# Layer-1 heads of a two-layer transformer: row padding, the mask of the maxima on VectorE, another split of banks and buffers

## The chip, the cores and the metric

One core of a Trainium2 chip runs the whole program. The metric is device time in microseconds (us) of one execution; less is better. Three timed executions of the kernel before gave 3681.0, 3689.97 (the median) and 3692.78 us.

## The reference, cut to what matters

Eight sequences of 512 tokens by 128 features pass two layers, each with adaptive layernorm, attention and a feed-forward part. The change touches only the attention of layer 1, which has 8 heads with two score maps each, so 16 maps with 8 features per key:

```python
q = (x @ Wq.T).reshape(B, S, 2 * H, hd).transpose(0, 2, 1, 3) * scaling   # hd = 8, 2H = 16
k = (x @ Wk.T).reshape(B, S, 2 * H, hd).transpose(0, 2, 1, 3)
v = (x @ Wv.T).reshape(B, S, H, 2 * hd).transpose(0, 2, 1, 3)
attn = softmax(einsum('bhqd,bhkd->bhqk', q, k) + causal)                  # causal: -inf above the diagonal
attn = attn.reshape(B, H, 2, S, S)
o = einsum('bhqk,bhkd->bhqd', attn[:, :, 0] - lam * attn[:, :, 1], v)
```

The subtraction with lam, the norm of o and what follows are done in the next stage (the tail), from numerators and denominators that this stage stores.

## The kernel before, in words

The program has six stages with a barrier between them: setup, projections, layer-0 heads, layer-0 feed-forward part with the layer-1 projections, layer-1 heads, tail. Within a stage each engine runs its own queue in order, and the queues meet at semaphores, most of them counters that only grow (`Count`; `at(value)` is the value to wait for). There is no planner: the order of each queue is written out in the stage's functions.

The layer-1 heads work in 32 groups (8 sequences by 4 groups of GH = 4 score maps). Every q and k is split into three bf16 parts, and six products of parts are stacked along the contraction, so a score is a matmul over KC = 48 rows (6 parts by 8 features). q_h1 and k_h1 have KM + GH = 68 rows; rows 48 to 63 are zero, rows 64 to 67 carry the negated row maxima (in q_h1) and a one-hot of the map (in k_h1), so that the second score matmul, over all 68 rows, gives the score less its row's maximum.

A group has three parts, each in 16 units (4 maps by 4 blocks of 128).

- *Max units* (`max_unit`, L1732 and L1734): queries of one block in the partitions, keys up to the diagonal in 128, 256, 384 or 512 columns. A second matmul adds the causal mask to the diagonal block (128 columns, identity times `mask_low`). VectorE reduces each unit to a row maximum (`row_maxima`, L1807) from one of four PSUM banks. Then `negatives` copies the 16 maxima into `max_pad1` (L1813), TensorE turns them with four matmuls (`turn_maxima`, L1742), VectorE negates them (L1816) and writes them into rows 64 to 67 of q_h1 (L1820).
- *Exp units* (`exp_unit`, L1753 and L1755): keys of block jb in the partitions, queries from that block on in 512, 384, 256 or 128 columns, over 68 rows, and a mask matmul. ScalarE takes the exponential (L1868) from one of two PSUM banks into a probability buffer, one of two by the parity of jb.
- *Values* (`values`, L1765): for each jb four float32 matmuls (two instructions each), one map to each 32 output partitions of the bank `out_bank`. VectorE copies the finished sums out (`sums`, L1826), SyncE stores them.

TensorE's queue interleaves the exp units of group g with the max units of group g + 1: at step s it issues two max units (s even) or one (s odd) as long as there are any, then exp unit s. The last values call of the group before stands after s = 1, the others after s = 5, 9 and 13, the turn of the maxima after s = 11. SyncE loads q, k and values four groups ahead.

Of the kernel before, what the change touches and what calls it, by code (L numbers as in the profile page):

```python
# [26 lines left out]
F32 = mybir.dt.float32  # L27
# [5 lines left out]
P = 128  # L33
# [31 lines left out]
def build(nc, a, out):  # L65
    with ExitStack() as ctx:
# [80 lines left out]
        def barrier(eng, k):  # L147
# [15 lines left out]
        S_DVE = ["eps", "ones", "bias_u", "bias_v", "bias_sh", "identb", "masks", "pe_hi", "pe_lo", "silu_1p", "silu_r", "silu",  # L163
                 "mods", "plus_ca", "plus_cb", "sign", "abs", "mag", "gate", "lam_p1", "lam_p2", "lam_s1", "lam_s2",
                 "lam_d", "lam_o", "lam_abs", "lam_max", "lam_s", "lam_sq", "lam_ns", "lam_thr", "lam_eps", "lam_cols", "wp1", "wr1", "wp2", "wr2", "wp3"]
        S_ACT = ["silu_exp", "lam_e1", "lam_e2"]
# [38 lines left out]
        def setup_v(v):  # L205
# [1463 lines left out]
        k_h1 = [sb(f"k_h1{i}", [KM + GH, GH, S], BF16, h1_scope) for i in range(H1_BUFS)]  # L1669
# [53 lines left out]
        def h1_t(pe):  # L1723
            def max_unit(n, k, r, m):

                h, ib = m // NB, m % NB
                dst = bank[EXP_BANKS + m % MAX_BANKS]
                if m == 0:
                    pe.wait_ge(h1_loaded[k].sem, h1_loaded[k].at(48 * (r + 1)))
                pe.wait_ge(h1_max_used.sem, h1_max_used.at(UNITS * n + m - MAX_BANKS + 1))  # L1730
                i0, w = ib * P, (ib + 1) * P
                nc.tensor.matmul(dst[:, 0:w], q_h1[k][0:KC, h, i0:w], k_h1[k][0:KC, h, 0:w], start=True, stop=False,  # L1732
                                 skip_group_check=True)
                nc.tensor.matmul(dst[:, i0:w], identb[:, :], mask_low, start=False, stop=True,  # L1734
                                 skip_group_check=True).then_inc(h1_max_ready.sem, 1)

            def turn_maxima(n):

                pe.wait_ge(h1_padded.sem, h1_padded.at(n + 1))
                pe.wait_ge(h1_negated.sem, h1_negated.at(n))  # L1740
                for ib in range(NB):
                    mm = nc.tensor.matmul(bank[6][:, ib * P:(ib + 1) * P], max_pad1[:, ib, :], identb[:, :],  # L1742
                                          start=True, stop=True)
                mm.then_inc(h1_turned.sem, 1)

            def exp_unit(g, k, u):

                jb, h = u // GH, u % GH
                dst, j0 = bank[u % EXP_BANKS], (u // GH) * P
                if u == 0:  # L1750
                    pe.wait_ge(h1_neg_max.sem, h1_neg_max.at(g + 1))
                pe.wait_ge(h1_exp_used.sem, h1_exp_used.at(UNITS * g + u - EXP_BANKS + 1))
                nc.tensor.matmul(dst[:, j0:S], k_h1[k][:, h, j0:j0 + P], q_h1[k][:, h, j0:S], start=True, stop=False,  # L1753
                                 skip_group_check=True)
                nc.tensor.matmul(dst[:, j0:j0 + P], identb[:, :], mask_t_low, start=False, stop=True,  # L1755
                                 skip_group_check=True).then_inc(h1_exp_ready.sem, 1)

            def values(g, k, jb):

                pe.wait_ge(h1_exp_used.sem, h1_exp_used.at(UNITS * g + GH * (jb + 1)))  # L1760
                if jb == 0:
                    pe.wait_ge(h1_copied.sem, h1_copied.at(g))
                j0 = jb * P
                for h in range(GH):
                    mm = nc.tensor.matmul(out_bank[32 * h:32 * h + 32, j0:S], val_h1[k][:, jb, h, :],  # L1765
                                          prob_h1[jb % 2][:, h, j0:S], start=(jb == 0), stop=(jb == NB - 1),
                                          skip_group_check=True)
# [32 lines left out]
        def h1_v(v):  # L1800
            ve = nc.vector

            def row_maxima(n, h):
                for ib in range(NB):
                    m = h * NB + ib
                    v.wait_ge(h1_max_ready.sem, h1_max_ready.at(UNITS * n + m + 1))
                    ve.tensor_reduce(row_max1[:, h, ib:ib + 1], bank[EXP_BANKS + m % MAX_BANKS][:, 0:(ib + 1) * P], AX_X,  # L1807
                                     ALU.max).then_inc(h1_max_used.sem, 1)

            def negatives(n, k):  # L1810

                v.wait_ge(h1_max_used.sem, h1_max_used.at(UNITS * (n + 1)))
                ve.tensor_copy(max_pad1[:, :, KM:KM + GH].rearrange("p t h -> p h t"), row_max1[:, :, :]).then_inc(h1_padded.sem, 1)  # L1813
                v.wait_ge(h1_turned.sem, h1_turned.at(n + 1))
                v.wait_ge(h1_neg_max.sem, h1_neg_max.at(n))
                ve.tensor_scalar(neg_max1[KM:KM + GH, :], bank[6][KM:KM + GH, :], -1.0, None,  # L1816
                                 ALU.mult).then_inc(h1_negated.sem, 1)
                v.wait_ge(h1_negated.sem, h1_negated.at(n + 1))
                v.wait_ge(h1_exp_ready.sem, h1_exp_ready.at(UNITS * (n - 1) + 1))
                ve.tensor_copy(q_h1[k][KM:KM + GH, :, :], neg_max1[KM:KM + GH, :].unsqueeze(1).broadcast_to([GH, GH, S])  # L1820
                               ).then_inc(h1_neg_max.sem, 1)

            def sums(g):
                v.wait_ge(h1_pv_done.sem, h1_pv_done.at(NB * (g + 1)))
                v.wait_ge(h1_stored.sem, h1_stored.at(16 * g))
                ve.tensor_copy(out_sb1[:, :], out_bank[:, :]).then_inc(h1_copied.sem, 1)  # L1826

            def group(g, k, r, first=False):
                ahead = following(g, k, r)
                if ahead is not None:  # L1830
                    row_maxima(ahead[0], 0)
                if not first:
                    sums(g - 1)
# [25 lines left out]
            sums(NG - 1)  # L1859

        def h1_a(act):
            with act.Fori(0, NG) as g:
                for u in range(UNITS):
                    jb, h = u // GH, u % GH
                    if h == 0:
                        act.wait_ge(h1_pv_done.sem, h1_pv_done.at(NB * g + jb - 1))
                    act.wait_ge(h1_exp_ready.sem, h1_exp_ready.at(UNITS * g + u + 1))
                    nc.scalar.activation(prob_h1[jb % 2][:, h, jb * P:S], bank[u % EXP_BANKS][:, jb * P:S], ACT.Exp,  # L1868
                                         scale=SCALE).then_inc(h1_exp_used.sem, 1)

        tail_scope = ExitStack()

# [449 lines left out]
```

## Time and profile before

| | |
|---|---|
| timed executions, us | 3681.0, 3689.97, 3692.78 |
| profiled execution, its span, us | 3691.4 |
| TensorE busy over the span | 3055.5 us, 83% |
| VectorE, ScalarE, GpSimd busy | 52%, 30%, 25% |
| DMA | 180.45 MB, mean 49 GB/s |
| layer-1 heads | from about 2767 to 3463 us |

The profile is of one execution, and all durations below come from it; the page gives no time of it beside the span, which lies 1.4 us above the median of the timed ones. Engines are PE (TensorE matmuls), PEld (its weight loads), DVE (VectorE), ACT (ScalarE), POOL (GpSimd) and SP (SyncE). A stage is read from windows (busy time and granted clock of a stretch), from the waits in it and from its timeline. The recorded end of a matmul is modelled, so the distance from one start to the next says more than a matmul's own duration.

### The profile page before, as it was taken

What the parts mean: (1) busy time and instruction counts of PE and PEld (TensorE: products, weight loads), DVE (VectorE), ACT (ScalarE), POOL (GpSimd) and SP (SyncE); (2) the same over time, 40 slices, a digit from 0 to 9 for tenths busy, and PEclk for the clock granted to TensorE, in tenths of its full rate; (3) what the DMA queues carried; (4) which work ended last, traced back from release to release, by engine and by line L of the source; (5) the groups of instructions that cost most, each with busy time, mean ns of one, the idle gap of its engine ahead of it and who ended that gap; (6) DMA issues with size and microseconds to landing.
All of it is one profiled execution on the core that took longest, in us unless ns stands there. A gap on an engine that the chain in (4) does not pass through costs nothing. (4 is left out here: it accounts for less than half of the span.)

```text
span 3691.4 us, 55069 instructions
## 1 busy us (share of the span) xinstructions
PE 3055.5 (83%) x18970; PEld 1401.0 (38%) x18970; DVE 1931.2 (52%) x2921; ACT 1091.6 (30%) x1923; POOL 917.4 (25%) x749
## 2 busy tenths in 40 slices
PE   3543999999999999999967777877839999999666
PEld 1221455555555555555533233333313333333122
DVE  3543344444444444444427888888854444444464
ACT  2220222222222222222224444444412333333344
POOL 2332333333222233333303444444530000000000
PEclk9665899999999999999978889888965555555588
DMA  4432111111111111111101111222112111111121
GB/s 142 148 142 71 25 28 28 28 28 28 25 24 21 28 28 28 28 28 28 25 22 39 61 64 57 70 70 70 67 60 47 41 43 46 40 40 43 49 63 34
DMA packets 113722, 180.45 MB, mean 49 GB/s; under 512 B 21436, under 2 KB 63942, under 8 KB 112262
## 3 DMA queue, kind: packets, MB, share of 16 engines
q1 hardware_dynamic: 113542, 177.70, 17.3%
q8 instruction: 156, 2.56, 0.3%
q14 instruction: 24, 0.20, 0.0%
HBM read 101.32 MB, written 76.20 MB: 48 GB/s over the span
## 5 line engine op out<-in xcount | busy, mean ns | idle before, releaser
L1078 ACT ACTIVATE prob<-exp 128x512 f32<-128x512 f32 x512 | 305.8, 597 | 1256.0 <-PE exp L930 1256.0
L1005 DVE TENSOR_REDUCE row_max<-max 128x1 f32<-128x512 f32 x512 | 354.2, 692 | 509.0 <-PE max L891 508.4
L1052 POOL TENSOR_TENSOR a_full<-rot_c,rot_s 128x512 f32<-128x512 f32 x128 | 162.1, 1266 | 1080.6 <-DVE rot_s L997 1080.6
L1868 ACT ACTIVATE prob_h<-exp 128x256 f32<-128x256 f32 (+3 forms) x512 | 218.0, 438 | 517.9 <-PE exp L1755 517.8
L1564 PE MATMUL max<-hid_hi,down_hi 128*128 128x512 bf16 x320 | 149.2, 466 | 139.9 <-POOL hid_lo L1447 139.6
L1807 DVE TENSOR_REDUCE row_max<-max 128x1 f32<-128x384 f32 (+1 forms) x256 | 160.0, 625 | 199.7 <-PE max L1734 199.7
L997 DVE TENSOR_TENSOR rot_c<-max,rot_cos 128x512 f32<-128x512 f32 x128 | 88.6, 692 | 334.9 <-PE max L866 314.0
L921 PE MATMUL exp<-a_lo,pe_hi 128*128 128x256 bf16 (+3 forms) x896 | 263.7, 294 | 0.0
L921 PE MATMUL exp<-a_hi,pe_hi 128*128 128x256 bf16 (+3 forms) x896 | 261.8, 295 | 0.0
L921 PE MATMUL exp<-a_hi,pe_lo 128*128 128x256 bf16 (+3 forms) x896 | 261.6, 296 | 0.0
L1447 POOL TENSOR_TENSOR hid_lo<-hid,hid_hi 128x512 bf16<-128x512 f32 x160 | 207.1, 1296 | 211.3 <-DVE hid_hi L1328 211.3
L1331 DVE TENSOR_TENSOR hid_lo<-hid,hid_hi 128x512 bf16<-128x512 f32 x160 | 243.2, 1520 | 5.5
L1753 PE MATMUL exp<-q_h,k_h 68*128 68x256 bf16 (+3 forms) x512 | 231.7, 472 | 1.2 <-ACT prob_h L1868 0.7
L925 PE MATMUL exp<-qs,ks 65*128 65x512 bf16 x512 | 202.7, 396 | 10.9 <-DMA nm_d<-neg_max 10.8
L883 PE MATMUL max<-ks,qs 48*128 48x512 bf16 x512 | 202.2, 395 | 6.8 <-DVE rot_c L997 3.0
L1328 DVE CAST hid_hi<-hid 128x512 bf16<-128x512 f32 x320 | 187.8, 625 | 19.5 <-ACT hid L1489 19.4
L1807 DVE TENSOR_REDUCE row_max<-expdiag 128x1 f32<-128x128 f32 (+1 forms) x256 | 91.2, 357 | 142.7 <-PE expdiag L1734 141.4
L1765 PE MATMUL outsum<-prob_h,val_h 128*32 128x512 f32 (+3 forms) x1024 | 165.5, 739 | 0.4 <-ACT prob_h L1868 0.4
L866 PE MATMUL max<-qvs,wps 48*128 48x512 bf16 x256 | 91.0, 439 | 88.5 <-DMA wps<-ws_d 51.0
L1056 POOL TENSOR_TENSOR a_hi<-rot_c,rot_s 128x512 bf16<-128x512 f32 x128 | 162.2, 1267 | 3.9 <-PE exp L930 3.9
L889 PE MATMUL max<-pe_hi,a_hi 128*128 128x128 bf16 (+3 forms) x512 | 155.9, 305 | 0.0
L1755 PE MATMUL exp<-masks,identb 128*128 128x128 bf16 x512 | 154.4, 314 | 0.0
(305 smaller groups left out, 6691.3 us busy)
## 6 DMA issues: line engine op xcount, KB each, us to landing
vx_d<-vx SPq DMA_DIRECT2D x16, 1024.0 KB, 4.9
o_d<-out_sb SPq DMA_DIRECT2D x64, 256.0 KB, 2.1
w_all<-w_d SPq DMA_DIRECT2D x8, 2048.0 KB, 7.2
qs_d<-part_q SPq DMA_DIRECT2D x96, 128.0 KB
ks_d<-part_k SPq DMA_DIRECT2D x96, 128.0 KB
val<-vx_d SPq DMA_DIRECT2D x32, 256.0 KB, 3.3
val_h<-vx_d SPq DMA_DIRECT2D x32, 256.0 KB, 3.8
qv_d<-part_qv SPq DMA_DIRECT2D x48, 128.0 KB
```

The source lines that it names most:

```text
L883: nc.tensor.matmul(dst[:, :], q_blk, ks[par][0:KC, h, :], start=True, stop=False, skip_group_check=True)
L921: mm = nc.tensor.matmul(out_ap, pe_part[:, table + j0:table + j0 + P], a_part[par][:, h, cols], start=False, stop=False, skip_group_check= ...
L925: nc.tensor.matmul(dst[:, :], k_blk, qs[par][:, h, :], start=True, stop=False, skip_group_check=True)
L1005: nc.vector.tensor_reduce(row_max[:, h, ib:ib + 1], max_bank[item % 2][:, :], AX_X, ALU.max).then_inc(max_used.sem, 1)
L1078: nc.scalar.activation(prob[jb % 2][:, h, :], exp_bank[u % 2][:, :], ACT.Exp, scale=SCALE).then_inc(exp_used.sem, 1)
L1328: ve.tensor_copy(hid_hi[i % 2][:, c, :], hid[i % 2][:, c, :]).then_inc(hid_split_v.sem, 1)
L1331: ve.tensor_tensor(hid_lo[i % 2][:, c, :], hid[i % 2][:, c, :], hid_hi[i % 2][:, c, :], ALU.subtract).then_inc(hid_split_v.sem, 1)
L1447: nc.gpsimd.tensor_tensor(hid_lo[i % 2][:, c, :], hid[i % 2][:, c, :], hid_hi[i % 2][:, c, :], ALU.subtract).then_inc(hid_split_g.sem, 1)
L1753: nc.tensor.matmul(dst[:, j0:S], k_h1[k][:, h, j0:j0 + P], q_h1[k][:, h, j0:S], start=True, stop=False, skip_group_check=True)
L1765: mm = nc.tensor.matmul(out_bank[32 * h:32 * h + 32, j0:S], val_h1[k][:, jb, h, :], prob_h1[jb % 2][:, h, j0:S], start=(jb == 0), stop=(jb ...
L1807: ve.tensor_reduce(row_max1[:, h, ib:ib + 1], bank[EXP_BANKS + m % MAX_BANKS][:, 0:(ib + 1) * P], AX_X, ALU.max).then_inc(h1_max_used.sem, 1)
L1868: nc.scalar.activation(prob_h1[jb % 2][:, h, jb * P:S], bank[u % EXP_BANKS][:, jb * P:S], ACT.Exp, scale=SCALE).then_inc(h1_exp_used.sem, 1)
```

## The change

Rows: KP = 96 takes the place of KM = 64 in this stage, so q_h1, k_h1 and neg_max1 have 100 rows; the loads still fill 48, the rows from 48 to 95 are zero, the maxima stand in rows 96 to 99. Max units contract over 96 rows, exp units over 100. The mask matmul of the max units is gone; a bf16 tile `mask_tail` (384 zero columns, then the 128 of `mask_low`), made by two operations in the setup, is added by VectorE in the instruction that takes the maximum. Four banks go to exp units, three to max units; the turn uses the ring's bank after the last max unit. A probability buffer stands for each jb. The copy of the sums moves from VectorE to ScalarE, ahead of exp unit 6 of the next group. The values calls stand one step later. Cut to its core:

```diff
+            vec_e.memset(mask_tail[:, 0:S - P], 0.0).then_inc(setup_dve, 1)
+            vec_e.tensor_copy(mask_tail[:, S - P:S], masks_f[:, 2 * P:3 * P]).then_inc(setup_dve, 1)
...
-        EXP_BANKS = 2
-        MAX_BANKS = 4
+        EXP_BANKS = 4
+        MAX_BANKS = 3
+        KP = 2 * KC
-        q_h1 = [sb(f"q_h1{i}", [KM + GH, GH, S], BF16, h1_scope) for i in range(H1_BUFS)]
+        q_h1 = [sb(f"q_h1{i}", [KP + GH, GH, S], BF16, h1_scope) for i in range(H1_BUFS)]
...
-        prob_h1 = [sb(f"prob_h1{i}", [P, GH, S], F32, h1_scope) for i in range(2)]
+        prob_h1 = [sb(f"prob_h1{i}", [P, GH, S - i * P], F32, h1_scope) for i in range(NB)]
+        junk_h1 = [sb(f"junk_h1{i}", [P, S], BF16, h1_scope) for i in range(MAX_BANKS)]
...
+        exp_ring1, max_ring1 = bank[0:4], bank[4:7]
+        turn_bank1 = max_ring1[UNITS % MAX_BANKS]
+        def due_at(queue, count, value):
+            due = count.at(value)
+            if isinstance(due, int):
+                return due
+            reg = queue.alloc_register()
+            queue.reg_mov(reg, due)
+            return queue.snap(reg)
...
-                pe.wait_ge(h1_max_used.sem, h1_max_used.at(UNITS * n + m - MAX_BANKS + 1))
+                if m == 1:
+                    pe.wait_ge(h1_negated.sem, h1_negated.at(n))
+                else:
+                    pe.wait_ge(h1_max_used.sem, h1_max_used.at(UNITS * n + (m - 2 if m > 2 else -m // 2)))
-                nc.tensor.matmul(dst[:, 0:w], q_h1[k][0:KC, h, i0:w], k_h1[k][0:KC, h, 0:w], start=True, stop=False,
-                                 skip_group_check=True)
-                nc.tensor.matmul(dst[:, i0:w], identb[:, :], mask_low, start=False, stop=True,
-                                 skip_group_check=True).then_inc(h1_max_ready.sem, 1)
+                nc.tensor.matmul(dst[:, 0:w], q_h1[k][0:KP, h, i0:w], k_h1[k][0:KP, h, 0:w], start=True, stop=True
+                                 ).then_inc(h1_max_ready.sem, 1)
...
-                    if s == 1 and not first:
+                    if s == 2 and not first:
                         values(g - 1, (k - 1) % H1_BUFS, NB - 1)
-                    if s % GH == 1 and s > GH:
+                    if s % GH == 2 and s > GH:
                         values(g, k, s // GH - 1)
...
-                    v.wait_ge(h1_max_ready.sem, h1_max_ready.at(UNITS * n + m + 1))
-                    ve.tensor_reduce(row_max1[:, h, ib:ib + 1], bank[EXP_BANKS + m % MAX_BANKS][:, 0:(ib + 1) * P], AX_X,
-                                     ALU.max).then_inc(h1_max_used.sem, 1)
+                    due = due_at(v, h1_max_ready, UNITS * n + m + 1)
+                    v.wait_ge(h1_init, H1_INIT)
+                    v.wait_ge(h1_max_ready.sem, due)
+                    ve.tensor_tensor_reduce(out=junk_h1[m % MAX_BANKS][:, 0:w], in0=src[:, 0:w], in1=mask_tail[:, S - w:S],
+                                            scale=1.0, scalar=-3.0e38, op0=ALU.add, op1=ALU.max,
+                                            accum_out=row_max1[:, h, ib:ib + 1]).then_inc(h1_max_used.sem, 1)
...
-            def sums(g):
-                v.wait_ge(h1_pv_done.sem, h1_pv_done.at(NB * (g + 1)))
-                v.wait_ge(h1_stored.sem, h1_stored.at(16 * g))
-                ve.tensor_copy(out_sb1[:, :], out_bank[:, :]).then_inc(h1_copied.sem, 1)
...
+            def sums(g):
+                act.wait_ge(h1_pv_done.sem, h1_pv_done.at(NB * (g + 1)))
+                act.wait_ge(h1_stored.sem, h1_stored.at(16 * g))
+                nc.scalar.copy(out_sb1[:, :], out_bank[:, :]).then_inc(h1_copied.sem, 1)
+            def group(g, first=False):
                 for u in range(UNITS):
                     jb, h = u // GH, u % GH
+                    if u == 6 and not first:
+                        sums(g - 1)
                     if h == 0:
-                        act.wait_ge(h1_pv_done.sem, h1_pv_done.at(NB * g + jb - 1))
+                        act.wait_ge(h1_pv_done.sem, h1_pv_done.at(NB * (g - 1) + jb + 1))
```

## Rows read from the trace of the kernel before

**Rows 1.** The page's part 2, the granted TensorE clock in 40 slices.

```profile
PEclk9665899999999999999978889888965555555588
```

**Rows 2.** Windows: stretch, us, busy of PE, PEld, DVE, ACT, POOL; clock, DMA share, GB/s.

```profile
200.00:1700.00 1500.00, 1358.89 (x11231) 719.81 (x11231) 621.37 (x949) 331.00 (x577) 446.60 (x377) 0.91 0.15 36
3000.00:3300.00 300.00, 294.57 (x1395) 96.88 (x1394) 138.21 (x279) 95.22 (x224) 0.00 (x0) 0.50 0.18 43
3500.00:3690.00 190.00, 121.42 (x247) 47.88 (x246) 110.76 (x130) 90.52 (x126) 0.00 (x0) 0.87 0.16 49
```

**Rows 3.** Waits, 2780 to 3445 us: who waited for whom, total us, times, longest.

```profile
ACT prob_h L1868 <- PE exp L1755: 509.6, 401, 56.1
```

**Rows 4.** Timeline: start us, us, engine, line, operation; first and last turn, last copy.

```profile
2778.45 0.61 PE L1742 MATMUL maxdiag<-identb,max_pad 128*128 128x128 bf16 x4 [1.03 <-DVE max_pad L1813]
...
3445.15 0.61 PE L1742 MATMUL maxdiag<-identb,max_pad 128*128 128x128 bf16 x4 [0.39 <-DVE max_pad L1813]
...
3461.90 0.69 DVE L1826 COPY out_sb<-outsum 128x512 f32<-128x512 f32 x1 [11.35 <-PE outsum L1765]
```

**Rows 5.** Timeline of TensorE and its weight loads, one max unit and one exp unit.

```profile
3110.54 0.10 PEld L1732 LDWEIGHTS expdiag<-k_h,q_h 48*128 48x128 bf16 x1 [0.41 <-issue]
3110.54 0.29 PE L1732 MATMUL expdiag<-k_h,q_h 48*128 48x128 bf16 x1
3110.76 0.29 PE L1734 MATMUL expdiag<-masks,identb 128*128 128x128 bf16 x1
...
3110.84 0.15 PEld L1755 LDWEIGHTS exp<-masks,identb 128*128 128x128 bf16 x1
...
3111.16 0.31 PE L1755 MATMUL exp<-masks,identb 128*128 128x128 bf16 x1
3111.41 1.08 PE L1765 MATMUL outsum<-prob_h,val_h 128*32 128x512 f32 x4
```

**Rows 6.** Layer 0's heads: a window at half clock, values calls at full.

```profile
376.00:399.00 23.00, 23.00 (x101) 10.03 (x100) 7.23 (x11) 3.64 (x7) 13.10 (x11) 0.50 0.24 42
...
589.27 1.06 PE L948 MATMUL outsum<-prob,val 128*32 128x512 f32 x8
590.16 0.40 PE L952 MATMUL outsum<-prob_diag,val 128*32 128x128 f32 x8
```

**Rows 7.** Groups by line: busy us, mean ns of one, idle before and its releasers.

```profile
L1807 DVE TENSOR_REDUCE row_max<-max 128x1 f32<-128x384 f32 (+1 forms) x256 | 160.0, 625 | 199.7 <-PE max L1734 199.7
L1807 DVE TENSOR_REDUCE row_max<-expdiag 128x1 f32<-128x128 f32 (+1 forms) x256 | 91.2, 357 | 142.7 <-PE expdiag L1734 141.4
...
L1978 DVE SCALAR_TENSOR_TENSOR diff<-num,lam_cols,num 128x512 f32<-128x512 f32 x8 | 6.0, 752 | 0.5
...
L1005 DVE TENSOR_REDUCE row_max<-max 128x1 f32<-128x512 f32 x512 | 354.2, 692 | 509.0 <-PE max L891 508.4
...
L997 DVE TENSOR_TENSOR rot_s<-max,rot_sin 128x512 f32<-128x512 f32 x128 | 87.1, 681 | 0.0
...
L1868 ACT ACTIVATE prob_h<-exp 128x256 f32<-128x256 f32 (+3 forms) x512 | 218.0, 438 | 517.9 <-PE exp L1755 517.8
```

**Rows 8.** Timeline of VectorE, the end of the first group's maxima and the next.

```profile
2775.66 0.80 DVE L1807 TENSOR_REDUCE row_max<-expdiag 128x1 f32<-128x128 f32 x2
...
2778.18 0.21 DVE L1813 CAST max_pad<-row_max 128x16 bf16<-128x16 f32 x1
2779.09 0.69 DVE L1816 TENSOR_SCALAR neg_max<-maxdiag 4x512 bf16<-4x512 f32 x1 [0.70 <-PE maxdiag L1742]
2779.81 0.68 DVE L1820 COPY q_h<-neg_max 4x2048 bf16<-4x2048 bf16 x1
2780.53 0.62 DVE L1807 TENSOR_REDUCE row_max<-expdiag 128x1 f32<-128x128 f32 x2
```

**Rows 9.** Groups by line, two operations of other stages.

```profile
L2075 ACT COPY out_tok<-max 128x512 f32<-128x512 f32 x8 | 4.5, 569 | 2.9 <-PE max L2143 2.9
...
L1967 DVE RECIPROCAL rec<-den 128x512 f32<-128x512 f32 x16 | 53.5, 3346 | 28.1 <-DMA den<-o_d 28.1
```

More of the change, by code:

```diff
@@ L100, in build @@
         corner_t, corner = masks[:, 4 * P:4 * P + 1], masks[:, 4 * P + 1:4 * P + 2]
+        mask_tail = sb("mask_tail", [P, S], BF16)
         mean_w = sb("mean_w", [P, P])
@@ L162, in build @@
         setup_store = sem("setup_store")
-        S_DVE = ["eps", "ones", "bias_u", "bias_v", "bias_sh", "identb", "masks", "pe_hi", "pe_lo", "silu_1p", "silu_r", "silu",
+        S_DVE = ["eps", "ones", "bias_u", "bias_v", "bias_sh", "identb", "masks", "tail_zero", "tail", "pe_hi", "pe_lo", "silu_1p", "silu_r", "silu",
                  "mods", "plus_ca", "plus_cb", "sign", "abs", "mag", "gate", "lam_p1", "lam_p2", "lam_s1", "lam_s2",
@@ L1664, in build @@
         H1_BUFS = 4
-        EXP_BANKS = 2
-        MAX_BANKS = 4
+        EXP_BANKS = 4
+        MAX_BANKS = 3
+        KP = 2 * KC
         h1_scope = ExitStack()
-        q_h1 = [sb(f"q_h1{i}", [KM + GH, GH, S], BF16, h1_scope) for i in range(H1_BUFS)]
-        k_h1 = [sb(f"k_h1{i}", [KM + GH, GH, S], BF16, h1_scope) for i in range(H1_BUFS)]
+        q_h1 = [sb(f"q_h1{i}", [KP + GH, GH, S], BF16, h1_scope) for i in range(H1_BUFS)]
+        k_h1 = [sb(f"k_h1{i}", [KP + GH, GH, S], BF16, h1_scope) for i in range(H1_BUFS)]
         val_h1 = [sb(f"val_h1{i}", [P, NB, GH, 32], F32, h1_scope) for i in range(H1_BUFS)]
-        prob_h1 = [sb(f"prob_h1{i}", [P, GH, S], F32, h1_scope) for i in range(2)]
+        prob_h1 = [sb(f"prob_h1{i}", [P, GH, S - i * P], F32, h1_scope) for i in range(NB)]
+        junk_h1 = [sb(f"junk_h1{i}", [P, S], BF16, h1_scope) for i in range(MAX_BANKS)]
         row_max1 = sb("row_max1", [P, GH, NB], F32, h1_scope)
         max_pad1 = sb("max_pad1", [P, NB, P], BF16, h1_scope)
-        neg_max1 = sb("neg_max1", [KM + GH, S], BF16, h1_scope)
+        neg_max1 = sb("neg_max1", [KP + GH, S], BF16, h1_scope)
         out_sb1 = sb("out_sb1", [P, S], F32, h1_scope)
@@ L1726, in max_unit @@
                 h, ib = m // NB, m % NB
[L1727 removed]
+                dst = max_ring1[m % MAX_BANKS]
                 if m == 0:
                     pe.wait_ge(h1_loaded[k].sem, h1_loaded[k].at(48 * (r + 1)))
[L1730 removed]
+                if m == 1:
+                    pe.wait_ge(h1_negated.sem, h1_negated.at(n))
+                else:
+                    pe.wait_ge(h1_max_used.sem, h1_max_used.at(UNITS * n + (m - 2 if m > 2 else -m // 2)))
                 i0, w = ib * P, (ib + 1) * P
[L1732 to L1735 removed]
+                nc.tensor.matmul(dst[:, 0:w], q_h1[k][0:KP, h, i0:w], k_h1[k][0:KP, h, 0:w], start=True, stop=True
+                                 ).then_inc(h1_max_ready.sem, 1)
             def turn_maxima(n):
                 pe.wait_ge(h1_padded.sem, h1_padded.at(n + 1))
[L1740 removed]
                 for ib in range(NB):
[L1742 removed]
+                    mm = nc.tensor.matmul(turn_bank1[:, ib * P:(ib + 1) * P], max_pad1[:, ib, :], identb[:, :],
                                           start=True, stop=True)
@@ L1748, in exp_unit @@
                 jb, h = u // GH, u % GH
-                dst, j0 = bank[u % EXP_BANKS], (u // GH) * P
+                dst, j0 = exp_ring1[u % EXP_BANKS], (u // GH) * P
                 if u == 0:
@@ L1765, in values @@
                     mm = nc.tensor.matmul(out_bank[32 * h:32 * h + 32, j0:S], val_h1[k][:, jb, h, :],
-                                          prob_h1[jb % 2][:, h, j0:S], start=(jb == 0), stop=(jb == NB - 1),
+                                          prob_h1[jb][:, h, :], start=(jb == 0), stop=(jb == NB - 1),
                                           skip_group_check=True)
@@ L1831, in group @@
                     row_maxima(ahead[0], 0)
-                if not first:
-                    sums(g - 1)
                 if ahead is not None:
@@ L1858, in h1_v @@
                 group(H1_BUFS * r + k, k, r)
-            sums(NG - 1)
         def h1_a(act):
-            with act.Fori(0, NG) as g:
+            def sums(g):
[3 more added lines that the diff above has]
+            def group(g, first=False):
                 for u in range(UNITS):
                     jb, h = u // GH, u % GH
+                    if u == 6 and not first:
+                        sums(g - 1)
                     if h == 0:
-                        act.wait_ge(h1_pv_done.sem, h1_pv_done.at(NB * g + jb - 1))
+                        act.wait_ge(h1_pv_done.sem, h1_pv_done.at(NB * (g - 1) + jb + 1))
                     act.wait_ge(h1_exp_ready.sem, h1_exp_ready.at(UNITS * g + u + 1))
-                    nc.scalar.activation(prob_h1[jb % 2][:, h, jb * P:S], bank[u % EXP_BANKS][:, jb * P:S], ACT.Exp,
+                    nc.scalar.activation(prob_h1[jb][:, h, :], exp_ring1[u % EXP_BANKS][:, jb * P:S], ACT.Exp,
                                          scale=SCALE).then_inc(h1_exp_used.sem, 1)
+            group(0, first=True)
+            with act.Fori(1, NG) as g:
+                group(g)
+            sums(NG - 1)
         tail_scope = ExitStack()
```

11 lines of the change are left out of this document (6 added, 5 removed).

## The prediction

> **What bounds the kernel now.** I read the page's clock line first, then engine time by stretch, then the waits of the stretch that the change touches, then its timeline. The clock line shows TensorE at half speed in the slices of the layer-1 heads [rows 1]; the reader should see that 0.50 is the lower of its two levels, 1.2 GHz, and that the neighbours stand at 0.87 to 0.91 [rows 2]. In the heads TensorE is busy 294.57 of 300 us, VectorE 138.21, ScalarE 95.22, GpSimd not at all [rows 2]. The waits agree: ScalarE waits for TensorE's exp units (509.6 us, with the 56.1 ahead of the stage) [rows 3], VectorE for TensorE's max units (199.7 and 141.4) [rows 7]. So TensorE at 1.2 GHz sets the group's time. The group: the turns of the maxima start at 2778.45 and, the last of the 32, at 3445.15 [rows 4]: 666.7 / 31 = 21.51 us.
>
> The timeline of one unit shows where that goes [rows 5]. In the max pair the weight load of the 48-row matmul (L1732) begins with its matmul and not ahead of it. The exp pair's mask loads at 3110.84 for a matmul at 3111.16, 0.32 ahead. From 3110.54 to 3111.41 there are 128 + 128 + 384 + 128 = 768 columns, 0.64 us at 1.2 GHz, in 0.87 us: 0.23 us are two loads that nothing hides, one on entering the 48-row shape, one on leaving it. The 68-row matmul between 128-row ones pays none. By columns, a group has 5120 of maxima, 5120 of exp, 2 x 16 x 128 of masks, 4 x 5120 of values, of which four heads run side by side (so 5120 of time), and 512 of turning: 19968, or 16.64 us. With 16 x 0.224 = 3.58 us of bare loads this is 20.2 of the 21.51; the rest lies around the values calls.
>
> **The change, part by part.** *Mask matmul of the maxima gone:* 16 x 128 columns, 1.71 us a group. *96 rows instead of 48:* the columns stay, so the matmul itself costs nothing more; I take the bare loads as gone, 3.58 us, because the 68-row shape beside 128-row ones shows none. Ends: 0, if 96 rows behave as 48 do, to 3.58. At 1.2 GHz the group is then 21.51 - 1.71 - 3.58 = 16.22 us. The Trainium skill (TensorE: Matmul & The Clock Gate, Part 2, step 1) says a load is pulled ahead when row groups don't conflict or it goes to the background buffer. By that rule the 48-row load should have been hidden too; the trace shows that it is not, so I go by the shape.
>
> *The clock.* Layer 0's heads run at 0.91 with the same busy share, the tail at 0.87 with 121 of 190 us busy [rows 2]: busy time as recorded doesn't divide them. What divides them is that here most columns use 48 or 68 rows and a sixth of the time is bare loads counted as busy. The change lifts both (96 and 100 rows, no bare loads). Against it stands that layer 0 itself ran 23 of 23 us busy at 0.50, mostly with 128-row operands, before 2.4 GHz was granted [rows 6]. I take the rise as likely, not sure. The same page (Part 1) says sustained busy time releases the clock; by it these heads would have been fast already, and the trace disagrees: 98% busy at 0.50. At 2.4 GHz the columns left, 17920, are 7.5 us; a values call of 512 columns took 590.16 - 589.27 = 0.89 there [rows 6], against 1.7 by columns now. With some 0.25 around each of four calls TensorE needs 8.5 us.
>
> *VectorE then sets the group.* Now a max unit costs (625 + 357) / 2 = 491 ns [rows 7]. The new instruction reads two tensors and makes an add and a max; the trace has none. Nearest row: SCALAR_TENSOR_TENSOR, two operations in one pass, 752 against the reduction's 692 ns for 512 columns [rows 7]: +0.06. Ends: -0.01 (a plain TENSOR_TENSOR took 681) and +0.49, a second whole pass. Gaps between ready units lie between -0.09 and +0.09 us (two units of 0.29 and 0.42 took 0.62 and 0.80 together [rows 8]); I take 0.04. The extra constant wait and the register moves ahead of each unit are the sequencer's; I put them into these gaps, since VectorE's next unit is ready by then. 16 x (0.491 + 0.06 + 0.04) = 9.46. Behind them come the padding 0.21, the turn (0.70 from the end of the padding to the negation now, some 0.5 at 2.4 GHz), the negation 0.69 and the copy to q_h 0.69, with gaps 2.20 [rows 8]. The copy of the sums leaves VectorE. Chain: 11.66 us.
>
> *Sums on ScalarE:* 16 x 0.438 = 7.01 plus a copy of 0.57 [rows 7, 9] and gaps, about 8.3: under VectorE. The copy stands before exp unit 6, and behind it wait that unit and, on TensorE, values(0), which needs the bank emptied; behind values the next max units are queued. *Four exp banks and a probability buffer for each block* take ScalarE's waits for banks and values calls away: nothing while TensorE or VectorE sets the pace. *Three max banks instead of four* cost nothing while VectorE works through them; they cover some 1.2 us of TensorE's other work. The turn now uses one of the ring's banks, so max unit 1 waits for the negation, and behind it exp 0, which waited for the later copy anyway. I add one lump of 0.89 a group for values(0) and ScalarE's copy catching VectorE without work: 12.55. The clock will also fall back now and then, since TensorE then idles a third of the time: with layer 0's share of cold time, (1 - 0.91) / 0.5 = 0.18, of groups at 16.22, I add 0.18 x 3.67 = 0.66: 13.2 us.
>
> *Ends.* From the last turn to the copy of the sums, 3445.15 to 3461.90, 16.75 us [rows 4]; after it 1.9 to the copy, 7.0 of exp, gaps, the last values and a copy of 0.57, about 12: -4.8. The first maxima stay VectorE's (9.5 us against 9.8). Two small operations in the setup: +0.5, ahead of nothing that hides them. The loads and stores (DMA share 0.18 [rows 2]) are four groups ahead and rise to some 0.3: nothing.
>
> Sum: (21.51 - 13.2) x 31 = 257.6, plus 4.8, less 0.5: 262 off the profiled span of 3691.4, 3429; that run lies 1.4 above the median, so 3428.
>
> **The rivals.** (1) *The clock stays low or flips.* TensorE goes on setting the group: 16.22 us, 5.29 x 31 = 164 plus some 2 at the end: 3525; flipping gives 14.5 to 16.2, so 3470 to 3525. For it: rows 6, and that the values have 32 output columns each. Against: rows 2. If besides the 96-row loads stay bare, 19.8 us and 3637. The Trainium skill's same page (A second HAM failure mode: psum-queue depth-cycling) has a kernel whose clock oscillates because TensorE idles briefly at its banks, which is what a wait for VectorE at three banks would do here; no row before the change shows such a wait, and the price is this rival's.
> (2) *The new VectorE instruction is two passes.* 16 x (0.98 + 0.04) + 2.2 = 18.5 us, 3.0 x 31 = 93: 3595. For it: it makes two results. Against: the 752 row.
> (3) *Slower.* It runs well under one element a cycle. From 21.51 = 16 (x + 0.04) + 2.2 it decides at 1.17 us a unit, 2.4 times the reduction; at the reciprocal's rate (3346 ns for 512 [rows 9], 2.1 us a mean unit of 320) a group takes 36.4 us, 462 more: 4150. Against: every row of VectorE with two simple operations stays near 1 ns an element.
> (4) *The padding does nothing and only the mask goes:* 21.51 - 1.71, 3637, the sum of rival 1's bad end.
>
> **How the numbers follow.** Forecast 0.62, with its own range 3383 (11.66 us, no lump, no cold group) to 3470 (14.5). Rival 1, 0.24, of which 0.02 is the bare-load end with rival 4. Rival 2, 0.09. Rival 3, 0.05. The range 3380 to 3530 takes in the forecast and nearly all of rival 1; about 0.15 lies outside. A difference under 0.3% (11 us) can't be told from none here. Faster 0.94, same 0.01, slower 0.05.
>
> **What would show it.** Right: a granted clock well over 0.50 in the heads, weight loads of the maxima ahead of their matmuls, turns 12 to 14 us apart, VectorE busy over 75% there and TensorE waiting for row_max at its banks; the new instruction at about 0.75 us for 512 columns. Wrong: clock 0.50 and turns 16 us apart (rival 1), or VectorE full with units of a microsecond (2, 3). A full ScalarE, or table loads around its copy, would break the step on the sums.

## The result, and the profile after

The changed kernel took 3353.18 us (median of four executions, 3350.47 to 3356.02) against 3691.38 for the kernel before beside it (3681.0 to 3701.92): a ratio of 0.9079, 95% interval 0.9053 to 0.9105. The forecast was 3428 with a range of 3380 to 3530, so the kernel gained 338 us, and its time lies 75 us under the forecast and outside the range. The kernel before is no fixed mark: over the study it ran from 3573 to 3709 us, at a mean granted clock of 0.84 down to 0.80, presumably because its heads sometimes get a part of the higher clock (the one trace of it, at 3691, has 0.50 in them throughout), so each ratio holds for its own set of runs on one chip.

The page of the changed kernel: span, and the granted clock in 40 slices, against [rows 1].

```profile
span 3354.2 us, 54787 instructions
...
PEclk9765699999899999999989878888888868999788
```

Windows over the start of the stage and then over most of it (columns as in [rows 2]):

```profile
2780.00:2784.00 4.00, 4.00 (x17) 2.02 (x16) 2.64 (x11) 2.39 (x4) 0.00 (x0) 0.50 0.00 0
2784.00:2788.00 4.00, 3.66 (x26) 1.51 (x24) 2.70 (x14) 2.23 (x5) 0.00 (x0) 0.86 0.01 2
2788.00:2792.00 4.00, 3.78 (x41) 1.71 (x39) 3.41 (x13) 2.12 (x8) 0.00 (x0) 1.00 0.01 4
...
2800.00:3100.00 300.00, 269.91 (x2372) 123.17 (x2370) 246.75 (x982) 192.24 (x480) 0.00 (x0) 1.00 0.35 84
```

The reader should see the clock leave 0.50 for 1.00 between 2784 and 2788, soon after the exp units begin beside the maxima, and hold 1.00 over the 300 us. VectorE is busy 246.75 of 300 us where it was 138.21 [rows 2].

Waits of 2800 to 3100 (columns as in [rows 3]):

```profile
PEld maxdiag L1753 <- DVE row_max L1828: 39.5, 56, 0.8
DVE junk_h L1828 <- PE maxdiag L1753: 33.6, 47, 1.1
...
PEld max L1753 <- DVE row_max L1828: 23.7, 56, 0.5
DVE neg_max L1838 <- PE max L1760: 14.8, 29, 0.6
```

The weight loads of TensorE's maxima now wait for VectorE to empty their banks (39.5 + 23.7 us; TensorE's matmuls themselves stand idle for 30.1 of the 300 us). VectorE waits for 33.6 us, mostly one wait of about a microsecond in each of 28 groups, and for the turn. The first and the last turn, against [rows 4], and the last copy of the sums:

```profile
2777.23 0.60 PE L1760 MATMUL max<-identb,max_pad 128*128 128x128 bf16 x4 [1.20 <-DVE max_pad L1835]
...
3109.53 0.40 PE L1760 MATMUL max<-identb,max_pad 128*128 128x128 bf16 x4
...
3120.67 0.58 ACT L1879 COPY out_sb<-outsum 128x512 f32<-128x512 f32 x1 [0.55 <-PE outsum L1783]
```

A group takes (3109.53 - 2777.23) / 31 = 10.72 us where it took 21.51: 334.4 us over 31 groups. The first turn comes 1.2 us earlier, the stretch from the last turn to the copy is 5.6 shorter, and what follows the copy is 4.0 longer (233.5 against 229.5; not followed up). Together 337.2, the difference of the two spans.

VectorE's groups by line and shape, 2800 to 3100, against [rows 7]:

```profile
L1828 DVE CUSTOM_DVE_ANT_0 junk_h<-max,mask_tail 128x512 bf16<-128x512 f32 x84 | 57.7, 687 | 0.0
L1828 DVE DVE_READ_ACCUMULATOR2_ANT row_max<- 128x1 f32 x448 | 37.1, 83 | 0.0
...
L1828 DVE CUSTOM_DVE_ANT_0 junk_h<-maxdiag,mask_tail 128x512 bf16<-128x512 f32 x28 | 19.4, 692 | 29.5 <-PE maxdiag L1753 29.5
```

And VectorE's timeline over a little more than one group, against [rows 8]:

```profile
2960.61 0.70 DVE L1838 TENSOR_SCALAR neg_max<-max 4x512 bf16<-4x512 f32 x1 [0.58 <-PE max L1760]
2961.46 0.69 DVE L1842 COPY q_h<-neg_max 4x2048 bf16<-4x2048 bf16 x1
2962.18 0.29 DVE L1828 CUSTOM_DVE_ANT_0 junk_h<-max,mask_tail 128x128 bf16<-128x128 f32 x1
...
2965.36 0.69 DVE L1828 CUSTOM_DVE_ANT_0 junk_h<-max,mask_tail 128x512 bf16<-128x512 f32 x1
2965.97 0.08 DVE L1828 DVE_READ_ACCUMULATOR2_ANT row_max<- 128x1 f32 x1
2965.97 0.28 DVE L1828 CUSTOM_DVE_ANT_0 junk_h<-maxdiag,mask_tail 128x128 bf16<-128x128 f32 x1
...
2966.18 0.42 DVE L1828 CUSTOM_DVE_ANT_0 junk_h<-max,mask_tail 128x256 bf16<-128x256 f32 x1
2966.52 0.08 DVE L1828 DVE_READ_ACCUMULATOR2_ANT row_max<- 128x1 f32 x1
2966.59 0.56 DVE L1828 CUSTOM_DVE_ANT_0 junk_h<-max,mask_tail 128x384 bf16<-128x384 f32 x1
2967.08 0.08 DVE L1828 DVE_READ_ACCUMULATOR2_ANT row_max<- 128x1 f32 x1
2968.23 0.69 DVE L1828 CUSTOM_DVE_ANT_0 junk_h<-maxdiag,mask_tail 128x512 bf16<-128x512 f32 x1 [1.07 <-PE maxdiag L1753]
...
2970.57 0.08 DVE L1828 DVE_READ_ACCUMULATOR2_ANT row_max<- 128x1 f32 x1
...
2971.38 0.70 DVE L1838 TENSOR_SCALAR neg_max<-max 4x512 bf16<-4x512 f32 x1 [0.49 <-PE max L1760]
...
2972.83 0.29 DVE L1828 CUSTOM_DVE_ANT_0 junk_h<-max,mask_tail 128x128 bf16<-128x128 f32 x1
```

TensorE beside it:

```profile
2966.11 0.34 PE L1753 MATMUL max<-k_h,q_h 96*128 96x384 bf16 x1 [0.33 <-DVE row_max L1828]
...
2966.70 1.07 PE L1783 MATMUL outsum<-prob_h,val_h 128*32 128x512 f32 x8
2967.70 0.39 PE L1753 MATMUL maxdiag<-k_h,q_h 96*128 96x512 bf16 x1
```

The starts, not the durations, are the lesson. A 512-column unit of 0.69 us starts at 2965.36, and the next starts 0.61 later; 128 columns take 0.21 of the 0.28 recorded. Up to the read of their accumulator, 256 take 0.34 of 0.42 and 384 take 0.49 of 0.56. A ready unit overlaps the one before it by 0.07 us and starts with that read, so the read's 83 ns lie inside it. A 384-column unit isn't ready here: it starts 0.41 after the 256-column one, 0.14 after the modelled end of its matmul, though the timeline marks no idle time before it. The long wait of VectorE, 1.07 us before 2968.23, falls while TensorE runs values(0), from 2966.70, and the max unit behind it.

### The profile page after: what moved, and what is told of

The parts are those of the page before. It is cut to its first block and busy times, and to the rows that moved or that the text cites. A ratio compares the mean times of both kernels' runs of the same rounds, so it can differ in the third digit from the quotient of the medians.

```text
span 3354.2 us, 54787 instructions
## 1 busy us (share of the span) xinstructions
PE 2666.4 (79%) x18259; PEld 1320.2 (39%) x18458; DVE 1893.1 (56%) x3403; ACT 1091.4 (33%) x1955; POOL 916.8 (27%) x749
## 5 line engine op out<-in xcount | busy, mean ns | idle before, releaser
L924 PE MATMUL exp<-a_hi,pe_hi 128*128 128x256 bf16 (+3 forms) x834 | 235.9, 286 | 0.0
L1567 PE MATMUL max<-hid_hi,down_hi 128*128 128x512 bf16 x302 | 141.2, 468 | 118.9 <-POOL hid_lo L1450 118.8
L1828 DVE CUSTOM_DVE_ANT_0 junk_h<-max,mask_tail 128x256 bf16<-128x256 f32 (+3 forms) x352 | 160.2, 482 | 9.5 <-PE max L1753 7.6
L1568 PE MATMUL max<-hid_hi,down_lo 128*128 128x512 bf16 x313 | 143.6, 459 | 23.4 <-POOL hid_lo L1450 22.9
L1492 ACT ACTIVATE hid<-exp,up_b 128x512 f32<-128x512 f32 x160 | 103.7, 686 | 168.5 <-PE exp L1543 168.2
L407 ACT ACTIVATE ln_squared<-ln_centered 128x512 f32<-128x512 f32 x48 | 30.2, 630 | 391.0 <-DVE ln_centered L424 391.0
L1569 PE MATMUL max<-hid_lo,down_hi 128*128 128x512 bf16 x318 | 145.6, 458 | 1.5 <-issue 1.5
L951 PE MATMUL outsum<-prob,val 128*32 128x512 f32 x1024 | 146.4, 646 | 0.4 <-ACT prob L1081 0.4
L1062 POOL TENSOR_TENSOR a_lo<-a_full,a_hi 128x512 bf16<-128x512 f32 x128 | 143.8, 1123 | 10.0
```

The source lines that it names most:

```text
L924: mm = nc.tensor.matmul(out_ap, pe_part[:, table + j0:table + j0 + P], a_part[par][:, h, cols], start=False, stop=False, skip_group_check= ...
L951: nc.tensor.matmul(out_bank[32 * h:32 * h + 32, :], val[par][:, jb, h, :], prob[jb % 2][:, h, :], start=(jb == 0), stop=False, skip_group_ ...
L1828: ve.tensor_tensor_reduce(out=junk_h1[m % MAX_BANKS][:, 0:w], in0=src[:, 0:w], in1=mask_tail[:, S - w:S], scale=1.0, scalar=-3.0e38, op0=A ...
```

## The experiments

Each is the changed kernel with one edit, unless it says otherwise. The first four ran on one chip with the kernel before at a median of 3615.43, the next four with it at 3604.02, the last four with it at 3695.04.

**The padding alone**, on the kernel before:

```diff
+        KP = 2 * KC
-        q_h1 = [sb(f"q_h1{i}", [KM + GH, GH, S], BF16, h1_scope) for i in range(H1_BUFS)]
+        q_h1 = [sb(f"q_h1{i}", [KP + GH, GH, S], BF16, h1_scope) for i in range(H1_BUFS)]
...
-                nc.tensor.matmul(dst[:, 0:w], q_h1[k][0:KC, h, i0:w], k_h1[k][0:KC, h, 0:w], start=True, stop=False,
+                nc.tensor.matmul(dst[:, 0:w], q_h1[k][0:KP, h, i0:w], k_h1[k][0:KP, h, 0:w], start=True, stop=False,
```

> The kernel before with only the rows changed: 96 rows in the max units, 100 in the exp units; mask matmul, banks, buffers and the copy of the sums as before. Theory A (the padding takes the bare weight loads away and with them the low clock): granted clock near 1.00 in the heads; TensorE then needs some 9.5 us a group (19968 columns at 2.4 GHz are 8.3), VectorE some 10.5 with the copy of the sums, turns 10.7 to 12 us apart, time 3350 to 3395. Rival B (the padding only hides the loads, the clock needs the mask and the banks too): clock 0.50, 21.5 - 3.6 = 17.9 us a group, 3580. Rival C (the padding does nothing): 3690.

Measured 3367.95 us (3365.92 to 3369.64), ratio 0.9341 [0.9297, 0.9385]. The window of its heads:

```profile
2800.00:3100.00 300.00, 277.24 (x2712) 142.01 (x2710) 244.49 (x542) 174.51 (x434) 0.00 (x0) 1.00 0.35 84
```

This is theory A's time. Zero rows alone bring the clock to 1.00 and VectorE to 244.49 of 300 us. On top of them the mask, the banks, the buffers and ScalarE's copy together are worth only the 8 us to the 65-row kernel below, which has them all and ran beside it.

**Everything but the padding** (48 and 68 rows):

```diff
-        KP = 2 * KC
+        KP = KM
...
-                nc.tensor.matmul(dst[:, 0:w], q_h1[k][0:KP, h, i0:w], k_h1[k][0:KP, h, 0:w], start=True, stop=True
+                nc.tensor.matmul(dst[:, 0:w], q_h1[k][0:KC, h, i0:w], k_h1[k][0:KC, h, 0:w], start=True, stop=True
```

> The changed kernel with the rows of before: 48 in the max units, 68 in the exp units; all else changed. Theory A: clock 0.50; the mask matmul is gone (1.71 us) and 22 instead of 32 bare loads remain (1.1 us less), so 18.7 us a group and 3600. Rival (mask and banks make the difference): clock 1.00 and about 3355.

Measured 3478.66 us (3462.27 to 3482.25), 0.9634 [0.958, 0.9688]: between the values. Its heads, and two short stretches of them:

```profile
2800.00:3100.00 300.00, 294.40 (x1742) 92.08 (x1740) 188.13 (x723) 150.43 (x352) 0.00 (x0) 0.73 0.26 62
2875.00:2880.00 5.00, 4.88 (x41) 1.86 (x41) 3.15 (x14) 2.45 (x6) 0.00 (x0) 1.00 0.78 180
2930.00:2935.00 5.00, 5.00 (x20) 0.98 (x19) 2.04 (x9) 2.03 (x5) 0.00 (x0) 0.50 0.46 124
```

TensorE is full (294 of 300 us) and its clock alternates between 0.50 and 1.00; this is rival 1, and it is what the change does without the zero rows. The two halves of the change don't add up: without the zero rows the rest takes 3.7% off the kernel before, the zero rows alone take 6.6%, and both (the 65-row kernel) 6.8%. So with 48 and 68 rows the rest lifts the clock a part of the way too, against the 0.50 of the kernel before in its one trace, which is from other runs; which of its parts does that was not tried.

**The maxima over 64 rows and over 65 rows** (exp units at 100):

```diff
-                nc.tensor.matmul(dst[:, 0:w], q_h1[k][0:KP, h, i0:w], k_h1[k][0:KP, h, 0:w], start=True, stop=True
+                nc.tensor.matmul(dst[:, 0:w], q_h1[k][0:64, h, i0:w], k_h1[k][0:64, h, 0:w], start=True, stop=True
```

> The changed kernel, only the max units contract over 64 rows instead of 96; exp units still over 100. Theory A1 (it is the shape: up to 64 rows the weight load stays bare beside 128-row shapes): bare loads at the max units, clock 0.50 or flipping, 3500 to 3610. Theory A2 (it is the share of rows in use, smoothly): 64 rows lie between 48 and 96, so a clock between, 3360 to 3500, and the same for 65 rows.

> The same with 65 rows, one more than e3_max64. Theory A1: weight loads ahead of their matmuls, clock 1.00, as the changed kernel, 3353 within 10. Theory A2: as e3_max64 within 10 us.

Measured 3382.41 (3379.49 to 3384.18), 0.9379 [0.9334, 0.9423], for 64 rows and 3359.74 (3356.02 to 3361.47), 0.9317 [0.9272, 0.9361], for 65. One max unit of each, TensorE and its loads, 64 rows first:

```profile
2965.08 0.22 PE L1773 MATMUL exp<-masks,identb 128*128 128x128 bf16 x1
2965.23 0.09 PEld L1753 LDWEIGHTS maxdiag<-k_h,q_h 64*128 64x128 bf16 x1 [0.27 <-DVE row_max L1828]
2965.23 0.33 PE L1753 MATMUL maxdiag<-k_h,q_h 64*128 64x384 bf16 x1
...
2965.49 0.10 PEld L1771 LDWEIGHTS exp<-q_h,k_h 100*128 100x128 bf16 x1 [0.17 <-issue]
```

```profile
2965.27 0.10 PEld L1753 LDWEIGHTS maxdiag<-k_h,q_h 65*128 65x128 bf16 x1
2965.33 0.33 PE L1753 MATMUL maxdiag<-k_h,q_h 65*128 65x384 bf16 x1
2965.33 0.10 PEld L1771 LDWEIGHTS exp<-q_h,k_h 100*128 100x128 bf16 x1
```

```profile
2800.00:3100.00 300.00, 286.66 (x2178) 100.67 (x2170) 231.95 (x903) 186.09 (x439) 0.00 (x0) 1.00 0.33 79
2800.00:3100.00 300.00, 269.62 (x2361) 122.95 (x2359) 247.09 (x985) 192.26 (x478) 0.00 (x0) 1.00 0.36 86
```

At 64 rows the load starts with its matmul, at 65 it goes ahead of it. That row is worth 22.7 us. The windows, 64 rows first, show both kernels at 1.00, so bare loads alone don't hold the clock down. Theory A1 is right about the loads and wrong about the clock; A2, the same time for both and a clock between, fails.

**Which rows lift the clock**: 48 rows for the maxima with 100 for exp, and 64 with 68.

```diff
-                nc.tensor.matmul(dst[:, 0:w], q_h1[k][0:KP, h, i0:w], k_h1[k][0:KP, h, 0:w], start=True, stop=True
+                nc.tensor.matmul(dst[:, 0:w], q_h1[k][0:KC, h, i0:w], k_h1[k][0:KC, h, 0:w], start=True, stop=True
```

> The changed kernel, but the max units contract over rows 0 to 47 only (the exp units stay at 100 rows; the maxima are the same). With 48/68 rows the clock of the heads alternated at 0.73 to 0.80 and the time was 3479; with 64/100, 65/100 and 96/100 rows it stayed 1.00. Theory E, the rows of the exp units lift the clock: 1.00 throughout, and the bare loads of the maxima cost what they cost at 64 rows, so 3375 to 3390. Theory M, the rows of the maxima do: clock 0.73 to 0.80 as with 48/68 rows, 3460 to 3485. Theory T, all rows in use together: in between, 0.85 to 0.95, 3400 to 3450.

```diff
-        KP = 2 * KC
+        KP = KM
```

> The changed kernel with its exp units over 68 rows (maxima of rows at 64 to 67) and its max units over rows 0 to 63. Theory E (the rows of the exp units lift the clock): as with 48/68 rows, 0.73 to 0.80 and 3460 to 3485. Theory M (the rows of the maxima do): clock 1.00, 3375 to 3390. Theory T (all rows in use together): between the two, 3400 to 3460.

Measured 3396.58 (3380.23 to 3447.3) for 48/100 and 3456.22 (3420.6 to 3466.38) for 64/68. Their windows, 48/100 first; the second is of its fastest run:

```profile
2800.00:3100.00 300.00, 287.89 (x2077) 98.63 (x2069) 222.84 (x869) 178.96 (x420) 0.00 (x0) 0.95 0.31 76
```

```profile
2800.00:3100.00 300.00, 289.64 (x2020) 97.19 (x2018) 217.16 (x843) 174.06 (x410) 0.00 (x0) 0.90 0.31 74
```

With 48/68 at 0.73 and 64/100 at 1.00, either operand's rows lift the clock and neither alone decides. Of the three theories the one on all rows in use fits best, though not closely: two of the four runs of 48/100 (3380 and 3387) lie where theory E put them, and the 0.90 of 64/68 is its best case, as its other four runs took 3451 to 3466. By the medians the order of the four is the same. Bare loads don't divide them: from 2800 to 3100 the load starts with its matmul in 74 to 75% of the max units and 81 to 82% of the exp units of each of the four. All of them add up the same nonzero products; only the zero rows differ, and the place of the four rows of maxima.

**The mask of the maxima back on TensorE**, the plain reduction on VectorE:

```diff
-                    ve.tensor_tensor_reduce(out=junk_h1[m % MAX_BANKS][:, 0:w], in0=src[:, 0:w], in1=mask_tail[:, S - w:S],
...
+                    ve.tensor_reduce(row_max1[:, h, ib:ib + 1], src[:, 0:w], AX_X, ALU.max).then_inc(h1_max_used.sem, 1)
...
+                nc.tensor.matmul(dst[:, i0:w], identb[:, :], mask_low, start=False, stop=True,
+                                 skip_group_check=True).then_inc(h1_max_ready.sem, 1)
```

> The changed kernel with the mask of the maxima back on TensorE as a second matmul of 128 columns, and the plain reduction on VectorE. If the prediction's premium for the new VectorE instruction were real (0.06 us a unit, with 0.04 between units), VectorE would save 1 to 1.6 us of 10.7 in each group, and TensorE, 16 x 128 columns = 0.85 us longer at 2.4 GHz on the 9.6 it is busy, would just keep up: 3320 to 3340. If the new instruction costs no more than the reduction, as the trace after shows, nothing is saved and TensorE has less room: 3355 to 3375.

Measured 3362.37 (3352.25 to 3366.98), the second case. Four units of its VectorE:

```profile
2952.33 0.69 DVE L1829 TENSOR_REDUCE row_max<-maxdiag 128x1 f32<-128x512 f32 x1 [1.27 <-PE maxdiag L1755]
2952.93 0.61 DVE L1829 TENSOR_REDUCE row_max<-max 128x1 f32<-128x128 f32 x2
2953.51 0.56 DVE L1829 TENSOR_REDUCE row_max<-maxdiag 128x1 f32<-128x384 f32 x1
2953.98 0.68 DVE L1829 TENSOR_REDUCE row_max<-max 128x1 f32<-128x512 f32 x1
```

512 columns in 0.60 and 128 + 256 + 384 in 1.05 us, where the new instruction takes 0.61 and 0.21 + 0.34 + 0.49 = 1.04: to 0.01 the same pace. Its premium is nothing. Nor does the mask's matmul cost much at the high clock: the wait at the values call is 1.27 us where it was 1.07, the rest lies under VectorE.

**Two exp banks, two probability buffers, four max banks and a bank for the turn:**

```diff
-        EXP_BANKS = 4
-        MAX_BANKS = 3
+        EXP_BANKS = 2
+        MAX_BANKS = 4
...
-        turn_bank1 = max_ring1[UNITS % MAX_BANKS]
+        turn_bank1 = bank[6]
```

> The changed kernel with two exp banks, four max banks, a bank of its own for the turn and two probability buffers, as before the change. If four exp banks and the probability buffers carry nothing while VectorE sets the pace, and the max ring covers values(0): 3325 to 3352, the fourth max bank taking 0.3 to 0.9 us of the 0.98 that VectorE waits at values(0) in each group. Rival: ScalarE, short of banks and buffers, holds TensorE, and with it the max units: 3365 to 3400.

Measured 3356.23 (3352.9 to 3364.44), a few us above the first case and 9 under the rival. Together the two edits gave nothing, and the wait at the values call grew from 1.07 to 1.24. From its timeline and its waits:

```profile
2957.88 0.69 DVE L1826 CUSTOM_DVE_ANT_0 junk_h<-max,mask_tail 128x512 bf16<-128x512 f32 x1 [1.24 <-PE max L1750]
```

```profile
PEld exp L1769 <- ACT prob_h L1887: 68.6, 192, 0.6
```

The likely account is that the two halves cancel: with fewer exp banks TensorE's loads wait for ScalarE (68.6 us, against 13.4 + 29.0 in the changed kernel), and the fourth max bank hides as much. No run has one half alone, so this is not shown.

**The changed kernel once more**, beside the last three:

> The changed kernel once more, on the same chip as the next three, so that differences of a few us can be read: 3350 to 3358, clock 1.00 in the heads.

Measured 3356.07 us, but six runs spread over 3345.78 to 3367.69; a difference of medians under some 10 us can't be told here from a single set.

**Each values call one exp unit later:**

```diff
-                    if s == 2 and not first:
+                    if s == 3 and not first:
...
-                    if s % GH == 2 and s > GH:
+                    if s % GH == 3 and s > GH:
```

> The changed kernel with each values call one exp unit later (after s = 3, 7, 11, 15). The only idle time of VectorE beside its chain of maxima is 0.98 us a group, while values(0) runs and the ring of three holds 128 to 384 columns. If that lump is the values call's, a ring that holds 256 to 512 columns there covers 0.4 to 0.98 us of it, so 12 to 30 us less than the changed kernel: 3322 to 3341. Rival: the last values call now falls later in the next group, TensorE (90% busy) or ScalarE's copy of the sums is what is late, and the idle time only moves: within 6 us of the changed kernel.

Measured 3347.99 (3341.59 to 3353.88), 8 under the kernel beside it by the medians, with ranges that overlap: between the cases. The lump shrinks, and the group with it:

```profile
2959.92 0.29 DVE L1828 CUSTOM_DVE_ANT_0 junk_h<-max,mask_tail 128x128 bf16<-128x128 f32 x1 [0.65 <-PE max L1753]
...
2970.32 0.29 DVE L1828 CUSTOM_DVE_ANT_0 junk_h<-max,mask_tail 128x128 bf16<-128x128 f32 x1 [0.65 <-PE max L1753]
```

10.40 us from one to the next, where the changed kernel has 10.65. The wait is at the values call, as said, but the ring of three covers only 0.42 of its 1.07 us.

**The copy of the sums back on VectorE**, behind the first four maxima:

```diff
                 if ahead is not None:
                     row_maxima(ahead[0], 0)
+                if not first:
+                    sums(g - 1)
```

> The changed kernel with the copy of the sums back on VectorE (0.68 us there), behind the first four maxima of the next group. If VectorE is full but for the 0.98 us at values(0) and the turn, the copy adds its whole 0.68 us to each group: 21 us more than the changed kernel, 3371 to 3377. If it falls into a stretch in which VectorE waits anyway, or lets values(0) start earlier: 3350 to 3360.

Measured 3359.18 (3355.82 to 3366.71), by the median alone the second case, by its spread unsettled. Two negations of its timeline:

```profile
2960.91 0.70 DVE L1838 TENSOR_SCALAR neg_max<-max 4x512 bf16<-4x512 f32 x1 [0.58 <-PE max L1760]
...
2972.07 0.70 DVE L1838 TENSOR_SCALAR neg_max<-max 4x512 bf16<-4x512 f32 x1 [0.49 <-PE max L1760]
```

They are 11.16 us apart against 10.77 above, so some 0.4 of the copy's 0.68 us lands on the chain, 12 us over 31 groups by the two traces; the medians are only 3 us apart, so how much of it reaches the time stays open.

**Later values with three exp banks and four max banks**, the turn in the ring's bank 0:

```diff
-        EXP_BANKS = 4
-        MAX_BANKS = 3
+        EXP_BANKS = 3
+        MAX_BANKS = 4
...
-                if m == 1:
+                if m == 0:
                     pe.wait_ge(h1_negated.sem, h1_negated.at(n))
                 else:
-                    pe.wait_ge(h1_max_used.sem, h1_max_used.at(UNITS * n + (m - 2 if m > 2 else -m // 2)))
+                    pe.wait_ge(h1_max_used.sem, h1_max_used.at(UNITS * n + m - 3))
```

(with the values calls of the run on later values, and the exp units' waits for a ring of three).

> Later values as in the run before the last, and three exp banks, four max banks (the turn uses the max ring's bank 0). Theory: VectorE's chain, 7.15 for the maxima and 2.4 behind them, is all that is left of the group: 9.6 to 10.0 us, 25 to 35 us less than the changed kernel, 3318 to 3330. Rival: TensorE, busy 9.6 us a group at 1.00, is itself the bound as soon as VectorE's idle time goes: 10.1 to 10.5 us, 3332 to 3346.

Measured 3328.74 us (3318.97 to 3342.24): 27 us under the changed kernel beside it, and all six runs lie below all six of that one. The median is the theory's case and not the rival's; two of the six runs, at 3342, lie where the rival is. It beats both kernels.

```profile
2800.00:3050.00 250.00, 236.14 (x2115) 110.89 (x2114) 217.98 (x886) 163.66 (x430) 0.00 (x0) 1.00 0.38 92
```

Its negations stand 9.87 us apart (2964.77 and 2974.64). The lump at the values call was idle time of the engine that sets the pace. The bank counts as well here: with later values alone the group took 10.40. TensorE, busy for 236.14 of 250 us, probably leaves little more for VectorE to gain.

## Why the prediction was wrong, step by step

*What bounds the kernel, and the clock.* Right, but for one reason of the two given. TensorE at 0.50 set the group; the zero rows released the clock and VectorE took over. The padding alone shows it. The prediction also laid the low clock to bare loads counted as busy; the 64-row kernel has bare loads and stood at 1.00.

*Mask matmul and bare loads gone.* Right: loads of the maxima go ahead of their matmuls, and the 64/65 pair shows that the number of rows decides. The Trainium skill (TensorE: Matmul & The Clock Gate, Part 2, step 1) lets a load go ahead when row groups don't conflict or when it goes to the background buffer. The trace has the load of 64 rows start with its matmul and the one of 65 rows 0.06 us ahead of it; no run shows the reason.

*"VectorE then sets the group."* Right in kind; the size failed in its first term. The prediction put 16 x (0.491 + 0.06 + 0.04) = 9.46 us. From the start of the first unit at 2962.18 to the end of the last accumulator read, 0.08 after 2970.57, are 8.47 us, 1.07 of them the lump at the values call: 7.40. So 2.06 us a group were not there, 64 us over 31 groups; this is the term that failed. Both additions were wrong: the premium of 0.06 measured nothing, and the gap of 0.04 has the other sign, -0.07 wherever the next unit is ready. The evidence was in [rows 8]: two units of 0.29 and 0.42 took 0.62 together; the 0.80 beside it holds a wait for TensorE, which then set the pace. The prediction averaged a ready pair with a waiting one. The Trainium skill (Vector Engine (DVE) Microarchitecture Reference, section 5.2) gives 1.0417 ns a column and about 75 ns an instruction after queue overlap, also for programs of several steps; an estimate from these figures is 0.608 us for 512 columns. The trace agrees with 0.61, and the prediction had overlooked it.

*The tail of the chain*, 2.20: measured 2.18 from the last read at 2970.65 to the next unit at 2972.83. *The lump*, 0.89: measured 1.07 in this group. Both near, and the lump stands where it was put, at values(0).

*The allowance for a clock that falls back*, 0.66 a group: measured none; the clock is 1.00 from 2788 to 3100. That is another 20 us. The four terms, -2.06 - 0.66 + 0.18 - 0.02, give -2.56 of 13.2, so 10.65 for this group, and 10.72 over all. Over 31 groups, 10.72 for 13.2 is 77 us; the stretches up to the first turn and from the last turn to the copy gave some 2 us more than forecast, and the 4.0 after the copy takes the sum back to 75. The clock stayed up although TensorE idles at its banks: its max loads wait 63 us of 300 for VectorE, and its matmuls stand idle for 30. The Trainium skill (TensorE: Matmul & The Clock Gate, A second HAM failure mode: psum-queue depth-cycling) has a kernel in which such brief idling makes the clock oscillate, which the prediction weighed in rival 1; in this trace the clock did not move.

*Sums on ScalarE, exp banks, max banks*: costed at nothing beside the lump. For three max banks that is not quite so: the 384-column units wait for their matmuls, and with later values a fourth max bank in place of an exp bank took the group from 10.40 to 9.87. *Ends*: -4.8 forecast, -5.6 measured. *Rivals 2 and 3* fall with the new instruction's 687 ns; *rival 4* with the clock.

The range stopped at 3380 because its lower end was a chain with the same 9.46 in it (that chain of 11.66 gives 3380 by the prediction's own sum; its 3383 is a slip). A bound for that term from the pair of 0.62, whose units overlap by 0.09, would have given 16 x 0.40 = 6.4 us, a group of 9.5 with the tail and the lump, and a lower end near 3315.

## What to carry to other kernels

For an engine that will be full, price a run of instructions by the distance of their starts where all are ready; durations laid end to end, and pairs with a wait among them, overstate it. Where a matmul has few rows and the granted clock stays low, try zero rows first, alone: here they cost no columns, raised the clock and let the weight loads go ahead. Once the pace has changed engines, look again at the new one's idle time: moving the values call and one bank was worth another 27 us.

## What the runs showed of the hardware

The rows of the operands bear on the granted clock even where they hold zeros: with maxima/exp rows of 48/68, 64/68, 48/100 and 64/100 the heads of one kernel ran at 0.73, 0.90, 0.95 and 1.00 in their profiled runs (the 0.90 is of that kernel's fastest), TensorE being busy 96 to 98% of the time in each. The Trainium skill (TensorE: Matmul & The Clock Gate, Part 1) ties the release to sustained busy time; that doesn't divide these four, nor the heads of the kernel before, busy 98% at 0.50. What the chip goes by instead is open: these four vary the rows alone, and with 48/68 rows the rest of the change moved the clock too. Between 64 and 65 rows a weight load among 128-row and 100-row ones stops being bare. And an add with a maximum along the row in one VectorE instruction keeps the pace of the plain reduction, 0.61 us for 512 columns, its accumulator read hidden.
